# Tracking the landing of the head stacks by halves of the heads, and interleaving query and key transfers by tile

### What does this kernel compute?

```python
x = _layernorm(tgt, ln1_g, ln1_b)
q, k, v = (_heads(t) for t in jnp.split(x @ sa_wqkv, 3, axis=-1))
wei = softmax(where(causal & ~pad, einsum('bhtd,bhsd->bhts', q, k) * scale, -inf))
result = tgt + _merge(einsum('bhts,bhsd->bhtd', wei, v)) @ sa_wproj + sa_bproj
xq, xs = _layernorm(result, ln2_g, ln2_b), _layernorm(src, ln2_g, ln2_b)
k2, v2 = (_heads(t) for t in jnp.split(xs @ ed_wkv, 2, axis=-1))
q2 = _heads(xq @ ed_wq)
wei2 = softmax(einsum('bhtd,bhjd->bhtj', q2, k2) * scale)
result = result + _merge(einsum('bhtj,bhjd->bhtd', wei2, v2)) @ ed_wproj + ed_bproj
result = result + relu(_layernorm(tgt, ln3_g, ln3_b) @ ff_w1 + ff_b1) @ ff_w2 + ff_b2
```

### What was edited?

Each stack step becomes two, one for each tile `m`, with six transfers and a semaphore of its own. PE waits for tile 0's two stacks at a unit's first maximum and for tile 1's at the first maximum that uses heads of tile 1 (the third of a self unit, the ninth of a cross unit). ACT, before it writes tile `m` of `qp` or `kp`, waits for the previous stack copied from tile `m` alone. In the table, `qk1` comes in the order 0, 2, 1, 3 instead of 0, 1, 2, 3; the self stacks go query 0, key 0, query 1, key 1; in `(5, 1)` the cross stacks are interleaved the same way, and in `(2, 1)`, `(5, 1)`, `(0, 1)`, `(7, 1)` the added entries push later entries of the quarter one deal back. No arithmetic is changed, and the transfers are the same in number and size.

```diff
-        (2, 1): [("ff1", 4), ("k2", 1, 0), ("resid", 1), ("k2", 1, 1), ("stack_k2", 1)],
+        (2, 1): [("ff1", 4), ("k2", 1, 0), ("stack_k2", 1, 0), ("resid", 1), ("k2", 1, 1), ("stack_k2", 1, 1)],
...
-        (3, 2): [("o2", 2), ("qk1", 0), ("ff2", 0), ("qk1", 1)],
-        (3, 3): [("qk1", 2), ("qk1", 3), ("ff2", 1)],
-        (4, 0): [[("o3", 2), ("stats2", 2)], ("stack_q1",), ("stack_k1",), ("mask",)],
+        (3, 2): [("o2", 2), ("qk1", 0), ("ff2", 0), ("qk1", 2)],
+        (3, 3): [("qk1", 1), ("qk1", 3), ("ff2", 1)],
+        (4, 0): [[("o3", 2), ("stats2", 2)], [("stack_q1", 0), ("stack_k1", 0)], [("stack_q1", 1), ("stack_k1", 1)], ("mask",)],
...
-    LAND = 16 * SLOTS * KT
+    LAND = 16 * SLOTS
...
+            def tile_before(stacks, own):
+                return before_in([t for t in stacks if t[-1] == m], own, 1)
+
+            if kind == "qk1" and step[-1] < KT:
+                return qp[:, m], NT, m, tile_before(q_stacks, ("stack_q1", q, m))
...
-                for m in range(KT):
-                    after(sp, s_p3, splits_of[m])
-                    for slot in range(SLOTS):
-                        sp.dma_start(dst[HD * slot:HD * (slot + 1), m * HH:(m + 1) * HH, 0:n], parts[:, m, part_of[slot], 0:n]).then_inc(landed, 16)
+                after(sp, s_p3, split)
+                for slot in range(SLOTS):
+                    sp.dma_start(dst[HD * slot:HD * (slot + 1), m * HH:(m + 1) * HH, 0:n], parts[:, m, part_of[slot], 0:n]).then_inc(landed(s), 16)
...
+                    m, first = divmod(i * (GH if u < BG else 1), HH)
                     if i == 0 and u < BG:
                         after(pe, s_mask, ("mask", q))
-                        after(pe, s_q1st, ("stack_q1", q))
-                        after(pe, s_k1st, ("stack_k1", q))
-                    elif i == 0:
-                        after(pe, s_q2st[b // 2], ("stack_q2", q, b // 2))
-                        after(pe, s_k2st[b], ("stack_k2", q, b))
+
+                    if first == 0 and u < BG:
+                        after(pe, s_q1st[m], ("stack_q1", q, m))
+                        after(pe, s_k1st[m], ("stack_k1", q, m))
+                    elif first == 0:
+                        after(pe, s_q2st[b // 2][m], ("stack_q2", q, b // 2, m))
+                        after(pe, s_k2st[b][m], ("stack_k2", q, b, m))
```

More of the change, by code:

```diff
@@ L388, in layer_kernel @@
         s_p3 = sem("part3_made")
[L389 to L392, removed]
+        s_q1st = [sem(f"q1_stack_landed{m}") for m in range(KT)]
+        s_q2st = [[sem(f"q2_stack_landed{h}_{m}") for m in range(KT)] for h in range(2)]
+        s_k1st = [sem(f"k1_stack_landed{m}") for m in range(KT)]
+        s_k2st = [[sem(f"k2_stack_landed{b}_{m}") for m in range(KT)] for b in range(BG)]
         s_mxf = sem("max_scores_made")
@@ L434, in layer_kernel @@
             signalled(s, od.of("mask"))
-        for b in range(BG):
-            signalled(s_k2st[b], [t for t in k2_stacks if t[2] == b], LAND)
+        for m in range(KT):
+            for b in range(BG):
+                signalled(s_k2st[b][m], [t for t in od.of("stack_k2") if t[2:] == (b, m)], LAND)
+            for h in range(2):
+                signalled(s_q2st[h][m], [t for t in od.of("stack_q2") if t[2:] == (h, m)], LAND)
+            signalled(s_q1st[m], [t for t in od.of("stack_q1") if t[2] == m], LAND)
+            signalled(s_k1st[m], [t for t in od.of("stack_k1") if t[2] == m], LAND)
         signalled(s_xt, od.of("load_tgt"), 16)
@@ L469, in split_of @@
         def split_of(step):
[L471 to L473 removed]
+            kind, q, m = step[0], step[1], step[-1] % KT
+            def tile_before(stacks, own):
+                return before_in([t for t in stacks if t[-1] == m], own, 1)
+            if kind == "qk1" and step[-1] < KT:
+                return qp[:, m], NT, m, tile_before(q_stacks, ("stack_q1", q, m))
             if kind == "qk1":
[L475 removed]
+                return kp[:, m], NT, KT + m, tile_before(k_stacks, ("stack_k1", q, m))
             if kind == "q2":
[L477 to L478 removed]
+                return qp[:, m], NH, 3 * KT + m, tile_before(q_stacks, ("stack_q2", q, step[2], m))
+            return kp[:, m], S, 2 * KT + m, tile_before(k_stacks, ("stack_k2", q, step[2], m))
         def landed(stack):
+            m = stack[-1]
             if stack[0] == "stack_q2":
[L483 removed]
+                return s_q2st[stack[2]][m]
             if stack[0] == "stack_k2":
[L485 to L486 removed]
+                return s_k2st[stack[2]][m]
+            return (s_q1st if stack[0] == "stack_q1" else s_k1st)[m]
         def misc_bank(step):
@@ L516, in v, with stack @@
                 sp.dma_start(dst, source.rearrange("(k p) -> p k", p=P)).then_inc(s_vec, 16)
-            def stack(parts, splits_of, n, dst, part_of, landed, free):
+            def stack(s, split, parts, n, dst, part_of, free):
+                m = s[-1]
                 after(sp, s_sc, free)
-                for m in range(KT):
-                    after(sp, s_p3, splits_of[m])
-                    for slot in range(SLOTS):
-                        sp.dma_start(dst[HD * slot:HD * (slot + 1), m * HH:(m + 1) * HH, 0:n], parts[:, m, part_of[slot], 0:n]).then_inc(landed, 16)
+                after(sp, s_p3, split)
+                for slot in range(SLOTS):
+                    sp.dma_start(dst[HD * slot:HD * (slot + 1), m * HH:(m + 1) * HH, 0:n], parts[:, m, part_of[slot], 0:n]).then_inc(landed(s), 16)
             def transfers(s):
@@ L550, in transfers @@
                     b, prev = s[2], cross_before(q, s[2])
-                    stack(kp, [("k2", q, b, m) for m in range(KT)], S, k2st[k2_place(q, b)], K_PART, s_k2st[b], prev and ("score", *prev, 3, 2))
+                    stack(s, ("k2", q, b, s[3]), kp, S, k2st[k2_place(q, b)], K_PART, prev and ("score", *prev, 3, 2))
                 elif kind == "o3" and s[2] >= BG:
```

15 lines of the change are left out of this document (6 added, 9 removed), and 10 rows, old and new, of the table fill.

### What did one profiled run look like?

How to read it: one execution, slowest core, us unless ns; L and a number is a source line. 1 busy time by engine, 2 the same in 40 slices (tenths; PEclk the granted TensorE clock), 3 DMA queues, 4 the chain that set the end, 5 groups by cost and what they waited for, 6 DMA issues and landing times.

```text
span 693.5 us, 14116 instructions
## 1 busy us (share of the span) xinstructions
PE 598.6 (86%) x5564; PEld 454.6 (66%) x5564; DVE 415.2 (60%) x982; ACT 326.6 (47%) x613; POOL 128.0 (18%) x370
## 2 busy tenths in 40 slices
PE   3587897997989998897989998797979999998696
PEld 3475675665767776675757776575767677766564
DVE  5983564695447644696547644686537654684471
ACT  3124343454535654345634655245634655374154
POOL 6602311021002211012002211112002211130010
PEclk9968997998989999999999999999999999999898
DMA  7292058192760049293671039194671048204700
GB/s 237 77 128 66 1 98 134 41 125 35 106 109 21 11 86 139 39 122 43 101 107 36 5 92 142 38 113 48 97 109 42 1 87 125 36 1 96 88 6 14
DMA packets 73121, 52.07 MB, mean 75 GB/s; under 512 B 21920, under 2 KB 72288, under 8 KB 73056
## 3 DMA queue, kind: packets, MB, share of 16 engines
q1 hardware_dynamic: 73056, 51.17, 46.2%
HBM read 14.36 MB, written 1.84 MB: 23 GB/s over the span
## 4 chain that ended last, share of the span: by engine, by line
PE 44%; SPq 14%; DMA 12%; DVE 9%; ACT 7%; issue 3%; POOL 1%; DVEq 0%; POOLq 0%; ACTq 0%
SPq L525 14%; PE misc L1058 7%; PE pvb L1029 6%; PE scb L1013 5%; PE misc L918 5%; PE mxb L997 5%; DMA k2st<-kp 4%; DMA k1st<-kp 4%; DMA tb<-in_x 4%; PE misc L920 3%; PE misc L919 3%; PE misc L1065 3%; DVE rem L764 3%; DVE negm L830 2%; ACT prob L701 2%
## 5 line engine op out<-in xcount | busy, mean ns | idle before, releaser
L701 ACT ACTIVATE prob<-scb 125x448 f32<-125x448 f32 (+1 forms) x256 | 137.2, 542 | 77.7 <-PE scb L1013 72.1
L830 DVE TENSOR_REDUCE negm<-mxb 112x1 f32<-112x375 f32 x256 | 130.1, 539 | 22.9 <-PE mxb L997 21.0
L1029 PE MATMUL pvb<-prob,v 125*17 125x112 f32 (+1 forms) x2048 | 97.5, 269 | 0.3 <-ACT ot L708 0.3
L997 PE MATMUL mxb<-k2st,q2st 96*112 96x375 bf16 x256 | 85.4, 349 | 2.4 <-DVE negm L830 1.6
L1013 PE MATMUL scb<-q2st,k2st 128*125 128x112 bf16 x768 | 79.0, 226 | 0.2
L1013 PEld LDWEIGHTS scb<-q2st,k2st 128*125 128x125 bf16 x768 | 67.7, 139 | 15.7 <-issue 7.6
L827 DVE TENSOR_REDUCE negm<-mxb 112x4 f32<-112x448 f32 x64 | 39.6, 619 | 61.7 <-PE mxb L994 61.4
L620 POOL CAST mparts<-negm 112x8 bf16<-112x8 f32 x64 | 12.1, 189 | 346.9 <-DVE negm L830 173.6
L1058 PE MATMUL misc<-wf,hT 128*112 128x256 f32 x256 | 60.4, 384 | 3.2 <-DVE rem L764 3.2
L1029 PEld LDWEIGHTS pvb<-prob,v 125*17 125x17 f32 (+1 forms) x2048 | 35.1, 96 | 36.3 <-issue 21.7
L1058 PEld LDWEIGHTS misc<-wf,hT 128*112 128x112 f32 x256 | 44.7, 179 | 14.7 <-DVE rem L764 4.7
(11 more groups left out here) (153 smaller groups left out, 1261.4 us busy)
## 6 DMA issues: line engine op xcount, KB each, us to landing
k2st<-kp SPq DMA_DIRECT2D x192, 93.8 KB, 4.5
xs<-in_ctx SPq DMA_DIRECT2D x16, 375.0 KB
q1st<-qp SPq DMA_DIRECT2D x48, 112.0 KB, 4.8
k1st<-kp SPq DMA_DIRECT2D x48, 112.0 KB, 7.7
q2st<-qp SPq DMA_DIRECT2D x96, 56.0 KB, 2.3
xn<-in_x SPq DMA_DIRECT2D x4, 448.0 KB, 11.3
tb<-in_x SPq DMA_DIRECT2D x8, 224.0 KB, 10.0
out<-ostage SPq DMA_DIRECT2D x16, 112.0 KB, 3.5
```

The costliest lines, as they stand in the source:

```text
L701: nc.scalar.activation(prob[0:rows, n % PROB_SLOTS, :], scb[n % SCORE_BANKS][0:rows, 0:GH * T], ACT.Exp, scale=SCALE).then_inc(s_ex, 1)
L830: V.tensor_reduce(negm[:, at, i:i + 1], mx[0:T, 0:S], axis=AX_X, op=ALU.max, negate=True).then_inc(s_mx, 1)
L997: mm = M(mx[0:T, 0:S], q2st[0:NROW, i, b * T:(b + 1) * T], k2st[k2_place(q, b)][0:NROW, i, 0:S], start=True, stop=True)
L1029: mm = M(pvb[32 * j:32 * j + VW, g * T:(g + 1) * T], vals, prob[0:rows, slot, j * T:(j + 1) * T], start=(c == 0), stop=(c == chunks(u) - 1))
```

### How long did it take before?

| | |
|---|---|
| median of 3 runs | 696.6 us (696.01 to 700.79) |
| the profiled execution | 695.22 us |
| its span, first to last instruction | 693.5 us |
| TensorE clock granted, mean of the span | 0.942 |
| PE busy | 598.6 us, 86% |
| DVE, ACT, POOL busy | 415.2, 326.6, 128.0 us |

### What happened to the run time?

Run time went down by 3.8%.

The changed kernel takes 671.3 us (median of 4 runs, 670.89 to 673.2) against 696.3 for the kernel before on the same chip: 25.0 us less, a ratio of 0.9621 with an interval of 0.9583 to 0.9659. The forecast was 667 in 655 to 684, faster at 0.89.

The account below looks back on a forecast made before the run. PE was taken to set the pace, with some idle time made by stack transfers. Gains 11.2 + 5.5 + 1.5 + 6.5 + 3.4 + 2.0 + 1.0 less costs 0.5 and 1.0 gave 29.6 us: 667 us, range 655 to 684.

Parts of the forecast that it names:

- 108.95: PE's 4.28 us k2 wait there: v2's first half goes into the wait, gain 1.0 us, ends 0 and 1.9.
- The self stacks in the running groups: First self maxima of three groups: PE's k1 waits go whole, since tile 0 lands early, gain 11.2 us.
- The start: First self maxima near 50 to 55: PE does two inside the wait, still stops for tile 1, gain 1.5 us.
- The cross key stacks: Three places: ACT's first part 0 stops waiting, DVE frees its bank, PE's v2 and `mT` come sooner, gain 6.5 us.
- The first rival: Cross key waits only move to the second tile, losing 12.9 us: 680, chance 0.20.
- The end: The 6.80 us wait at 646.84: PE does v2 inside it, then stands for tile 1's landing, gain 2.0 us.
- The clock: Stretches at 0.50 behind the self waits (5.5 us gained) and cross key waits (3.4) return to full clock.
- the second rival: The clock doesn't come back: PE keeps idling in short pieces, stretches stay at 0.50, losing 8.9 us: 676, chance 0.15.
- The added waits: 32 more maxima have a stack wait, long satisfied: cost 0.5 us, range 0 to 7.2.
- the reordered quarters: Seven places in units 5 and 7: back-to-back projections, the later may wait for its bank, cost 1.0 us.
- The third rival: Batches in flight finish mixed, so PE's first maximum waits nearly as long: 684, chance 0.07; with the first rival 693, 0.07.
- The fourth: Rival: in seven reordered places PE stands for the PSUM bank, 6.80 us each, 47.6 in all: 714, chance 0.04.

Follow-up runs that it names:

- the self half alone: Kernel before with only self queries and keys interleaved and awaited by tile, cross stacks issued and awaited whole: 683.0 us, ratio 0.9774.
- f2_loads_act_whole: e6_loads, with ACT waiting for both tiles of the previous stack before it writes either part 0: 667.6 us, ratio 0.9534.
- e7_filler: Changed kernel with twenty useless matmuls filling PE's wait for POOL in the first three groups: 664.3 us, ratio 0.9530.
- both runs on the order: The new quarter order added to the self half alone (e9_deals_only, 681.7 us), and the old order put into the changed kernel (e5_order, 673.2 us).
- e9_deals_only: The self half alone plus the changed kernel's order in units 2, 5, 0 and 7, cross stacks whole: 681.7 us, ratio 0.9767.
- e3b_act_whole: Changed kernel with ACT waiting for both tiles of the previous stack before writing either part 0, part 0 at full width: 678.0 us, ratio 0.9714.
- e5_order: Changed kernel with the old order of PE, ACT and DVE in units 2, 5, 0 and 7, stacks still by halves: 673.2 us, ratio 0.9644.
- e6_loads: Changed kernel with the loads of xn and xs moved from just ahead of tb in the queue: 655.5 us, ratio 0.9404.
- the whole-stack run: Changed kernel with ACT waiting for both tiles of the previous stack, its part 0 cut to one column by a loop variable: 668.6 us, ratio 0.9578.

### Why was the prediction right, and where it was off?

PE runs the same instructions in both traces, nearly all in the same order, so the difference of an instruction's two start times is what has been gained up to it. Taken between such instructions, of one execution each (23.8 us apart), the gains are:

| place | forecast, with the clock | gained | from the start pairs (before, after) |
|---|---|---|---|
| the start | 1.5 | 0.2 | up to 64.58, 64.35 |
| the place at 108.95 | 1.0 | 3.5 | 104.11, 102.89 to 118.30, 113.53 |
| self stacks, three groups | 16.7 | 14.7 | 130.86, 132.14 to 186.37, 182.27; 289.24, 282.51 to 343.80, 332.64; 446.13, 432.92 to 501.12, 483.04 |
| cross keys, three places | 9.9 | 11.8 | from there to 232.56, 224.34; 389.94, 374.77; 547.26, 525.54 |
| the end | 2.0 | 1.4 | 637.32, 615.15 to 655.04, 631.51 |
| the waits for POOL | none | -11.5 | 118.30, 113.53 to 130.86, 132.14; 272.58, 262.65 to 289.24, 282.51; 428.57, 413.12 to 446.13, 432.92 |
| added waits, order | -1.5 | nothing that shows | |
| the rest | none | 3.4 | what lies between |

*The self stacks in the running groups*, 11.2: right. The three waits are gone whole, the landings are the predicted ones, and nothing else was late at that point. Over whole runs the self half alone gave 15.8 of its 18.2; its rows here give 14.7 + 0.2.

*The start*, 1.5: 1.2 at the third maximum, for another reason than stated. PE could not do two maxima inside the wait, since until 52.62 it stood for DVE's bias rows, which in the kernel before were hidden under the longer wait for k1. It did them afterwards, between there and tile 1's landing. By 64.58 only 0.2 is left: the clock stays at 0.50 until 61.23, where it was 1.00 from 59.99 before.

*The cross key stacks*, 6.5: right in mechanism and size. At the three places PE's waits before v2 and `mT` were 1.94, 2.72 and 2.83 us in the trace before and are none, 0.26 and 0.64: 6.6 us. The first rival, that the wait only moves to the second tile, holds on ACT (1.15, 1.34 and 1.72 us at the second tile) but hardly on PE, whose steps there have the slack that was argued. That ACT's waits by tile carry it is shown by f2_loads_act_whole, 9.1 us with the loads out of the way.

*The end*, 2.0: right up to the step behind it. The wait of 6.80 at v2 became one of 5.13 at L1057, which needs the bank behind the second tile. The changed kernel was 22.2 us ahead before that place (615.15 against 637.32) and is 24.2 ahead at L1057 (624.28 against 648.47), 23.5 when its clock is back at 1.00. *108.95*, 1.0: too small. The wait fell from 4.28 to 3.10, v2's first part ran ahead of it, and the low clock around it went from 10.24 to 3.41 us: 3.5 us in all, lost again at once (below).

*The clock*, 5.5 + 3.4: right in sum, though not in its parts. The stretches behind the self and cross waits went back to 1.00 as forecast, so the second rival fell. What the self groups gained beyond their waits is 14.7 - 11.2 = 3.5, less than 5.5, as a half per us was too much (0.33 by e7_filler); at the cross keys it is 11.8 - 6.6 = 5.2, more than 3.4, as all three stretches went and not half of them. The prediction had found no row of a low clock without a long wait near it; the trace before has one, from 77.06 to 80.47 behind waits of 0.93, 0.62 and 0.54 us, and the changed kernel has not: 1.0 of the last row of the table.

*The added waits*, -0.5, and *the reordered quarters*, -1.0: nothing that shows; "issue" is 21.7 as before, and both runs on the order came out even.

*What the sum left out*, and the step that failed, is the wait for POOL. The prediction said that it "would only grow" and gave it no term. At three places it went from 0, 2.62 and 3.49 us to 3.96, 5.24 and 3.43: 6.5 more, and the low clock behind it from 6.8 to 23.9 us. By the table the two cost 11.5. At the first place this took back all that had been won: there the load of `tb` was issued 1.4 us sooner (102.9 against 104.3) but took 14.1 us instead of 12.1, so it landed no sooner, while PE came 4.8 us sooner. That the total still lies within 5 us of the forecast is partly luck: gains that had no term (3.4), costs that did not come (1.5) and the place at 108.95 (2.5 more than counted) made up over half of that loss.

With the loads moved, in both kernels, the change is worth 29.3, of which 13.5 is left for the cross half after the self half's 15.8; ACT's waits by tile are 9.1 of it. The other 4.4 may come from the interleaved cross transfers or PE's waits by tile (3.7 between e9_deals_only and e3b_act_whole, within their intervals); it is less than the noise of these runs, and that stays open.

*The third rival* fell with the landings; that batches keep their order also holds in every other run. Beside the first it was put at 693 with "some 4 us" left; by the sum's own terms 16.7 + 12.9 = 29.6, so nothing would be left and the time would be 697, within 1% as said. *The fourth* fell with e5_order and the changed kernel's rows: no wait of over 0.8 us for the remainder in units 5 and 7.

### What carries over to other kernels?

One semaphore over transfers that are needed at different times makes the first user wait for the last transfer. Splitting the wait was worth it here, for the self stacks without any change in the transfers' order; look first at when each part lands and when it is needed.

When a wait goes, list the waits that stand on something which moves less than the work in front of it, such as a load behind other transfers in a queue, and price their growth, because work that arrives earlier there waits longer. Here they took 11.5 us by the rows of the two traces, and moving two loads out of the way made the changed kernel 15 us faster.

An edit made for an experiment can change more than it names: a loop variable shortened an instruction and hid a loss of 6.5 us under a gain of 9.5. The duration and shape of the instruction in the trace showed it.

### What did the runs show that was not expected?

The low clock cost 0.33 us per us of stretch, though PE was busy in 19.9 of the 23.9 us: what paced the work there beside PE's clock was not tried.

The load of `tb` takes 14.6 us behind key stacks, `xs`, an output and `xn`, and 4.6 with `xs` and `xn` gone from there: what stands ahead of it, not the load, makes most of its time.

Shortening ACT's part 0 from 0.58 to 0.26 us was worth about 0.0067 of 697, 4.7 us, in the self half (0 to 10) and 9.5 in the whole-stack run (5 to 14): the step from a projection to its bank's release is on PE's path although ACT is busy for half the span.

The clock also fell behind short waits, without a long one near, and not each time. In the kernel before it is 0.50 from 77.06 to 80.47 behind waits of 0.93, 0.62 and 0.54 us; the changed kernel has the same three waits (at 74.85, 76.28 and 77.24) and stays at 1.00. In e6_loads it is 0.50 from 183.76 to 187.17 with PE busy throughout, after two waits of 0.78 and 0.66 us; a smaller pair, 0.26 and 0.59 at 338.48 and 339.70 in the changed kernel, left it at 1.00. These are the short pauses of the second rival, but each such stretch is of 3.4 us and none decides the result.
